# Row sums stored two groups at a time in 8 KB pieces, into scratch laid out by column and then line

### Which function is being tuned?

```python
q = jnp.einsum('oc,bchw->bohw', Wq, x) + bq[None, :, None, None]      # 64 channels
k = jnp.einsum('oc,bchw->bohw', Wk, x) + bk[None, :, None, None]
v = jnp.einsum('oc,bchw->bohw', Wv, x) + bv[None, :, None, None]      # 512 channels
energy_H = jnp.einsum('bchw,bciw->bhwi', q, k)
energy_H = jnp.where(diag, -jnp.inf, energy_H)
energy_W = jnp.einsum('bchw,bchj->bhwj', q, k)
attn = jax.nn.softmax(jnp.concatenate([energy_H, energy_W], axis=-1), axis=-1)
attn_H, attn_W = (attn[..., :h], attn[..., h:])
out = jnp.einsum('bciw,bhwi->bchw', v, attn_H)
out = out + jnp.einsum('bchj,bhwj->bchw', v, attn_W)
return gamma[0] * out + x
```

### Which lines change?

Two row groups now leave together, after each odd group: one store per half of the image, 64 partitions with one contiguous 8 KB piece each (four lines of 512 channels). Before, each group had a store per half, with two 2 KB pieces per partition. Scratch is laid out by column and then line, so that a store writes 8 KB in a row; a load for a column group then reads, per partition, four pieces of 2 KB from four columns, where it read one piece of 8 KB. There are two semaphores for the stores in place of four: `ost` is given back in halves of two groups instead of quarters of one.

```diff
--- before.py
+++ after.py
@@ -180,7 +180,7 @@
         xc_in = [sem(f"xc_in{i}") for i in range(C_RING)]
         zw_in = [sem(f"zw_in{i}") for i in range(S_RING)]
         last_in = sem("last_in")
-        sums_stored = [sem(f"sums_stored{i}") for i in range(O_RING)]
+        sums_stored = [sem(f"sums_stored{i}") for i in range(2)]
         stored = [sem(f"stored{i}") for i in range(2)]
         tail_stored = sem("tail_stored")
 
@@ -276,33 +276,36 @@
                     sp.wait_ge(xb_ok, (c.n - C_RING + 1) * LINES)
                 sp.dma_start(tiles[:, x_col_slot(c), :], x_cols[c.n]).then_inc(xc_in[c.n % C_RING], 16)
 
+            def sums_of(c, first, past):
+
+                return scratch[c.lines, PAD + first * C:PAD + past * C].rearrange("w (h n) -> h w n", n=C)
+
             def load_sums(c):
                 if c.n >= S_RING:
 
                     sp.wait_ge(joined_ok, (c.n - S_RING + 1) * LINES)
-                sp.dma_start(tiles[:, sums_slot(c), :],
-                             scratch[:, PAD + c.n * TILE:PAD + (c.n + 1) * TILE]).then_inc(zw_in[sums_slot(c)], 16)
+                sp.dma_start(tiles[:, sums_slot(c), :].rearrange("p (w n) -> p w n", w=LINES),
+                             sums_of(c, 0, H)).then_inc(zw_in[sums_slot(c)], 16)
 
             def load_early_sums(c):
 
                 tile_done(last_in_slot(sums_slot(c)))
-                for slot in range(O_RING):
-                    sp.wait_ge(sums_stored[slot], (NR - LATE - slot + O_RING - 1) // O_RING * 32)
+                sp.wait_ge(sums_stored[0], NR // 4 * 32)
+                sp.wait_ge(sums_stored[1], (NR // 4 - 1) * 32)
                 for second in range(2):
-                    rows = slice(second * (H // 2), second * (H // 2) + (NR - LATE) * PAIRS)
-                    sp.dma_start(tiles[rows, sums_slot(c), :],
-                                 scratch[rows, PAD + c.n * TILE:PAD + (c.n + 1) * TILE]).then_inc(last_in, 16)
+                    first = second * (H // 2)
+                    past = first + (NR - LATE) * PAIRS
+                    sp.dma_start(tiles[first:past, sums_slot(c), :].rearrange("p (w n) -> p w n", w=LINES),
+                                 sums_of(c, first, past)).then_inc(last_in, 16)
 
             def store_sums(g):
 
                 sp.wait_ge(zw_ok, (g.n + 1) * PAIRS)
-                sums = ost[:, :, :].rearrange("p s (o a c) -> p (s o) a c", o=O_RING // 2, c=C)
                 for second in range(2):
-                    first = second * (H // 2) + g.n * PAIRS
-                    sp.dma_start(scratch[first:first + PAIRS, PAD:PAD + WH * C]
-                                 .rearrange("a (w c) -> w a c", c=C),
-                                 sums[second * WH:(second + 1) * WH, g.n % O_RING]
-                                 ).then_inc(sums_stored[g.n % O_RING], 16)
+                    first = PAD + (second * (H // 2) + (g.n - 1) * PAIRS) * C
+                    sp.dma_start(scratch[:, first:first + TILE],
+                                 ost[second * WH:(second + 1) * WH, g.n // 2 % 2, :]
+                                 ).then_inc(sums_stored[g.n // 2 % 2], 16)
 
             def store_output(c, first, past, landed):
 
@@ -349,11 +352,12 @@
                     load_early_sums(c0)
                 if g >= NR - LATE:
                     late_sums(row(g))
-                store_sums(row(g))
+                if g % 2 == 1:
+                    store_sums(row(g))
 
             tile_done(last_in_slot(sums_slot(group(NR + 1))))
-            for slot in range(O_RING):
-                sp.wait_ge(sums_stored[slot], NR // O_RING * 32)
+            for slot in range(2):
+                sp.wait_ge(sums_stored[slot], NR // 4 * 32)
             load_sums(group(NR + 1))
             for u in range(NR, NR + NC):
                 c, after, ahead = group(u), group(u + S_RING), group(u + C_RING)
@@ -617,7 +621,7 @@
             def keep_sums(g, pair):
                 if pair == 0:
 
-                    wait(dve, sums_stored[g.n % O_RING], g.n // O_RING * 32)
+                    wait(dve, sums_stored[g.n // 2 % 2], g.n // 4 * 32)
 
                 dve.wait_ge(z_mm, g.line(2 * pair + 2))
                 nc.vector.tensor_copy(sums_out(g, pair), ps_z[pair][:, :]).then_inc(zw_ok, 1)
@@ -654,8 +658,7 @@
                 if r == 0:
 
                     if c.n < 2:
-                        for slot in range(c.s * O_RING // 2, (c.s + 1) * O_RING // 2):
-                            dve.wait_ge(sums_stored[slot], NR // O_RING * 32)
+                        dve.wait_ge(sums_stored[c.s], NR // 4 * 32)
                     wait(dve, stored[c.s], c.n // 2 * 16)
                     dve.wait_ge(small, c.n * SMALL + SMALL)
 
@@ -916,7 +919,7 @@
 def build_program(shapes):
     nc = bass.Bass("TRN2", target_bir_lowering=False)
     args = [nc.dram_tensor(n, shape, F32, kind="ExternalInput").ap() for n, shape in shapes.items()]
-    scratch = nc.dram_tensor("row_sums", (H, WH * C + PAD), F32, kind="Internal").ap()
+    scratch = nc.dram_tensor("row_sums", (WH, H * C + PAD), F32, kind="Internal").ap()
     out = nc.dram_tensor("out", (NC, P, TILE), F32, kind="ExternalOutput").ap()
     criss_cross(nc, *args, scratch, out)
     return nc
```

### Where does the old version spend its time?

The page is one execution under the profiler, slowest core; times in us unless marked ns, Lnnn a source line. Parts: engine busy times, 40 slices in busy tenths (PEclk is TensorE's granted clock), DMA queues, the critical chain, the costliest instruction groups (busy, mean ns, idle before and its releaser), DMA issues.

```text
span 518.4 us, 10320 instructions; the slowest of 8 cores (513.1 to 518.4 us)
## 1 busy us (share of the span) xinstructions
PE 496.1 (96%) x3010; PEld 368.2 (71%) x3010; DVE 323.2 (62%) x661; ACT 190.5 (37%) x549; POOL 168.7 (33%) x140
## 2 busy tenths in 40 slices
PE   3999999999999999857999999999999999999997
PEld 2766666666666666526888888888888888888885
DVE  0655555555556666645666677667766677677773
ACT  0533333333333333533344244424442444244410
POOL 1000000000000000261664566466646664666470
PEclk9999999999999999987999999999999999999999
DMA  7999999999999999947274457435643574457222
GB/s 207 325 346 320 315 328 332 328 326 327 329 325 321 325 333 258 317 161 202 88 241 145 161 186 243 141 156 192 245 139 157 193 242 140 157 194 243 83 82 81
DMA packets 26699, 119.68 MB, mean 231 GB/s; under 512 B 3198, under 2 KB 3198, under 8 KB 16542
## 3 DMA queue, kind: packets, MB, share of 16 engines
q1 hardware_dynamic: 26646, 119.03, 69.6%
HBM read 85.39 MB, written 33.55 MB: 229 GB/s over the span
## 4 chain that ended last, share of the span: by engine, by line
PE 92%; DMA 4%; SPq 1%; DVE 1%; issue 1%; ACT 0%; DVEq 0%; ACTq 0%
PE ps_y L757 12%; PE ps_y L869 11%; PE ps_y L871 11%; PE ps_y L870 11%; PE ps_z L817 10%; PE ps_y L764 6%; PE ps_t L825 6%; PE ps_t L859 6%; PE ps_e L787 3%; PE ps_e L783 3%; PE ps_p L803 3%; PE ps_z L844 3%; PE ps_z L843 3%; PE ps_z L842 3%; DMA row_sums<-ost 2%; DMA tiles<-x_rows 1%
## 5 line engine op out<-in xcount | busy, mean ns | idle before, releaser
L389 POOL TENSOR_TENSOR x_lo<-tiles,x_hi 128x512 fp32r<-128x512 f32 x64 | 82.7, 1294 | 117.4 <-ACT x_hi L474 117.4
L869 PE MATMUL ps_y<-wv_hi,t_hi 128*128 128x512 f32 x256 | 105.9, 414 | 0.5 <-DVE t_lo L634 0.5
L871 PE MATMUL ps_y<-wv_hi,t_lo 128*128 128x512 f32 x256 | 100.5, 393 | 0.0
L870 PE MATMUL ps_y<-wv_lo,t_hi 128*128 128x512 f32 x256 | 99.8, 390 | 0.0
L481 ACT ACTIVATE t_hi<-ps_t 128x512 fp32r<-128x512 f32 x64 | 38.1, 595 | 154.9 <-PE ps_t L859 154.7
L395 POOL TENSOR_TENSOR xb<-tiles,gbv 128x512 f32<-128x512 f32 x64 | 82.6, 1292 | 1.2 <-DVE ost L664 1.2
L664 DVE SCALAR_TENSOR_TENSOR ost<-ps_y,scale,xb 128x512 f32<-128x512 f32 x64 | 47.9, 749 | 47.7 <-PE ps_y L871 46.0
L629 DVE COPY x_turned<-ps_t 128x512 f32<-128x512 f32 x32 | 22.1, 691 | 88.5 <-PE ps_t L825 88.5
L401 POOL TENSOR_TENSOR wv_lo<-xb,wv_hi 128x512 fp32r<-128x512 f32 x4 | 5.1, 1300 | 214.9 <-ACT wv_hi L491 214.9
L757 PEld LDWEIGHTS ps_y<-tiles,wqk 128*128 128x128 f32 x256 | 47.0, 194 | 37.7 <-issue 32.5
L757 PE MATMUL ps_y<-tiles,wqk 128*128 128x256 f32 x256 | 65.2, 398 | 8.6 <-DMA tiles<-x_rows 8.6
(11 more groups left out here) (59 smaller groups left out, 676.8 us busy)
## 6 DMA issues: line engine op xcount, KB each, us to landing
tiles<-x_rows SPq DMA_DIRECT2D x31, 1024.0 KB, 15.3
x_lines_in<-x_lines SPq DMA_DIRECT2D x32, 512.0 KB, 14.7
row_sums<-ost SPq DMA_DIRECT2D x64, 256.0 KB, 12.7
tiles<-x_cols SPq DMA_DIRECT2D x16, 1024.0 KB, 8.5
tiles<-row_sums SPq DMA_DIRECT2D x15, 1024.0 KB, 6.5
out<-ost SPq DMA_DIRECT2D x15, 1024.0 KB, 4.8
tiles<-x_rows SPq DMA_DIRECT2D x4, 256.0 KB, 7.3
xb<-w_v SPq DMA_DIRECT2D x1, 1024.0 KB, 16.1
```

The costliest lines, as they stand in the source:

```text
L389: nc.gpsimd.tensor_tensor(x_lo[:, r, :], x_col(c, r), f32(x_hi[:, r, :]), ALU.subtract).then_inc(xcl_ok, 1)
L869: nc.tensor.matmul(bank, t_hi[:, r, l], wv_hi[:, ck, :], start=ck == 0, stop=False)
L870: nc.tensor.matmul(bank, t_hi[:, r, l], wv_lo[:, ck, :], start=False, stop=False)
L871: last = nc.tensor.matmul(bank, t_lo[:, r, l], wv_hi[:, ck, :], start=False, stop=ck == CK - 1)
```

### What were the times without the change?

| | before |
|---|---|
| time, median of 3 runs | 525.09 us (524.76 to 594.61) |
| the profiled execution's own time | 519.89 us |
| its span on the slowest core | 518.4 us |
| spans of the 8 cores | 513.1 to 518.4 us |
| TensorE (PE) busy | 496.1 us, 96% |
| VectorE (DVE) busy | 323.2 us, 62% |
| DMA, mean | 231 GB/s, 119.68 MB in 26699 packets |

### What did the forecast say?

TensorE was taken to limit the row stage, with DMA just as full; the turn to the column stage could move. Gains of 3 to 4 and 1.3 us, against 1 to 2 us lost, made 521.5 us, range 516 to 526.5 us.

### What happened to the run time?

The kernel needs nearly the same time, 0.41% more.

| | before | changed |
|---|---|---|
| time, median of 6 runs, same chip | 525.0 us | 527.19 us (526.54 to 528.26) |
| ratio of the times | | 1.0041, 95% interval 1.0028 to 1.0054 |
| the profiled execution's own time | 519.89 us | 527.41 us |
| its span on the slowest core | 518.4 us | 525.9 us |
| packets, mean rate | 26699, 231 GB/s | 26162, 228 GB/s |

The change costs 0.4%, about 2.2 us, which is small but clear of the spread. The traced execution of before took 519.89 us, 5 us less than the five undisturbed runs of the table (524.8 to 525.1 us), so the 7.5 us between the two spans overstate the change. The ratios leave out runs in which some cores had a lower granted clock, and on one chip cores 0 to 3 had a clock of 0.85 to 0.94 in every run, the kernel before included, so there only cores 4 to 7 are compared.

The account below looks back on a forecast made before the run.

Parts of the forecast that it names:

- The column stage at 170 GB/s and a share of 0.49 makes 347 GB/s when full, so 2 KB store pieces cost more, and 8 KB pieces drain the backlog.: Row stage, at 325 GB/s: 8 KB store pieces give back 0.3 to 0.4 us of DMA time in each 6.6 us.
- The store of groups 28 and 29 should land in 6 to 8 us, 3 to 4 us gained.: Turn to the column stage: this 1 MB store, ahead of the early loads, lands 3 to 4 us sooner than 10.44 us.
- Without the store of group 30 between the one-line loads, 1.3 us more.: Turn to the column stage: eight one-line loads without that store between them gain a further 1.3 us.
- The early load in 2 KB pieces may take 1 to 2 us longer.: Turn to the column stage: the early load of 960 KB may lose 1 to 2 us, counted against the gains.
- The column stage keeps its pace.: Column stage: no change in time, as its 1 MB loads land in 6.5 us of a group's 16.
- a store must land within three groups' time, so VectorE and then TensorE stall in each of 16 pairs, 532 us.: Row stage: stores must land within about 18 us; if two-group stores take 20 us, the time is about 532 us.

Follow-up runs that it names:

- the spread stores: The changed kernel with a third buffer and the two 512 KB stores of a pair issued one group apart: 523.25 us, ratio 0.9933 to the kernel before.

### Why was the prediction wrong?

The prediction was 521.5 us, 3 to 4 us less than before; measured were 527.2 us, 2.2 us more (ratio 1.0041, interval 1.0028 to 1.0054).

The main cause of the measured outcome is the pairing of the stores, not the layout and not the loads in 2 KB pieces. With the old layout and pieces kept and only the pairing done, the kernel took 522.8 us against 520.0 us, ratio 1.0054 (1.0037 to 1.0071). With the new layout and the 2 KB loads but one store per group it took 519.5 us, ratio 0.9994 (0.9976 to 1.0013). With pairs the DMA queue falls behind in the row stage: 317 GB/s against 323 between 30 and 200 us, on one chip, while TensorE is busy throughout in both. So the last store before the early load (the one whose landing the column stage waits for) takes 10.4 us to land instead of 6.7, though it leaves at the same time, and the first join is 3.6 us late. That it is the bunching, 1 MB entering a full queue at once every 13.3 us, is the best supported reading and not fully shown: with the same transfers of 512 KB, the two of a pair one group apart, and a third buffer, the ratio was 0.9933, on another chip. The third buffer without that had not helped (521.2 against 520.6 us, mean span of four cores, on one chip).

Step by step:

- **"The column stage at 170 GB/s and a share of 0.49 makes 347 GB/s when full, so 2 KB store pieces cost more, and 8 KB pieces drain the backlog."** This is the step that failed. The difference of two stages was put down to one cause, the piece size, though they also differ in how loads and stores are mixed and in how deep the queue is. Pieces of 4 KB, one store per group, gave 323 GB/s, the same as pieces of 2 KB. Pairs gave 317 GB/s with 2 KB pieces and 316 with 8 KB pieces (the latter on another chip). The backlog did not drain but grew, by an estimated 1.1 MB.
- **"The store of groups 28 and 29 should land in 6 to 8 us, 3 to 4 us gained."** It gained nothing. In the changed kernel's trace it took 10.4 us on the slowest core, and 11.0 us on the mean of the seven cores whose chain shows it. On one chip pairing alone raised it from 6.7 to 10.4 us. The 10.44 us that the step started from were the slowest core's; on the five other cores of that trace whose chain shows this store it landed in 5.9 to 7.2 us, so most cores had no 3 to 4 us to gain.
- **"Without the store of group 30 between the one-line loads, 1.3 us more."** The right mechanism with a size too large: from the issue of the early load to the first join it is 10.0 us in the kernel before and 9.3 us in the changed one, on the mean of cores 4 to 7, so 0.7 us. The issues came closer together, but the last one-line load landed later (4.4 against 2.7 us on the slowest cores).
- **"The early load in 2 KB pieces may take 1 to 2 us longer."** It did not: with the new layout alone the stretch from its issue to the first join is 10.1 us, against 10.0 us.
- **"The column stage keeps its pace."** Right: 279.4 us from first join to end with the new layout alone, 278.9 us before, and the 1 MB loads land in 6.7 us against 6.5.
- **The way named for slower, "a store must land within three groups' time, so VectorE and then TensorE stall in each of 16 pairs, 532 us."** The side was right, the reason and the size were not. The size does not follow from its own figures either: 20 us against 18 in each of 16 pairs would be 32 us, not 7. VectorE did wait, 8.3 us in three times on the slowest core, but with a third buffer this wait vanished and the first join stayed at 241.3 us against 241.1. TensorE waited for something else, the loads of `x_lines` in the longer queue: 3.4 us on the mean of the cores with pairs alone against 0.4 us in the kernel before on the same chip. There nearly all of it came beside the landing of the last store, which decided the time of the first join. In the changed kernel's own trace, 1.9 us of these waits came between 200 us and the leaving of the last store, on the mean of the cores, and it left some 3 us later than in the trace of before.

What stays open: why the queues move fewer bytes with pairs, at nearly the same busy share; whether the bunching or the 512 KB transfers lower the rate; and why the spread stores are faster than before by some 3.5 us. The third buffer, the 8 KB pieces and fewer transfers are all in that kernel, and they were not separated against the kernel before in whole runs. The step from the third buffer alone to the spread stores was also measured across two chips, each against before on its own.

### What carries over to other kernels?

Where the DMA engines are full, fewer and larger stores are not free: look at what enters the queue at once, and at how long the transfer that ends the stage then takes to land. If stores are paired, try spreading their issue over the steps of the loop; here that kernel was 0.7% faster than before. A wait that a change newly puts into the profile is a suspect, not the cause: a third buffer removed VectorE's wait of 8.3 us, and the first join stayed where it was. A landing time read on the slowest core is not that of the others: compare the cores before a gain is taken from it.

### What did the runs show of the hardware?

- Stores that leave in pairs of groups, 1 MB at once every 13.3 us, lowered the rate of a full queue: 317 against 323 GB/s over 170 us, at a busy share of 0.98 to 1.00. The Trainium skill, "DMA: Bandwidth & Descriptors", section "Bandwidth", advises to batch transfers to 1 MiB and more for 75% of the peak. Here going from 256 KB to 512 KB per store, in a queue that was never empty, gave no more bytes per second with pairs; no run here shows the rule's own case, one stream by itself.
- A load whose source has an outermost dimension of 4 went with a DMA share of 0.20 to 0.25 at 57 to 70 GB/s, and one of 1 MB took 17.9 us where the form with 128 outermost took a median of 6.7 us in the changed kernel. Pieces of 8 KB instead of 2 did not make up for it.
- Chips differ more than the change does: the kernel before took 520.0 us on one and 526.5 us on another, and 525.0 us beside the changed kernel. Only a ratio on one chip tells a difference of 0.4%.
